# Gating a Mamba tower's y in time-major order, with gathered gate rows, a scan that writes SBUF and a new order of steps

**Trace summary.** How to read it: one execution, slowest core, us unless ns; L and a number is a source line. 1 busy time by engine, 2 the same in 40 slices (tenths; PEclk the granted TensorE clock), 3 DMA queues, 4 the chain that set the end, 5 groups by cost and what they waited for, 6 DMA issues and landing times.

```text
span 2686.2 us, 37477 instructions
## 1 busy us (share of the span) xinstructions
PE 2307.4 (86%) x12208; PEld 1649.0 (61%) x12264; DVE 2345.9 (87%) x2079; ACT 1668.6 (62%) x4387; POOL 1647.4 (61%) x1482
## 2 busy tenths in 40 slices
PE   4799988756698989889888989898889898989899
PEld 1566665544575666666666757575757575757566
DVE  4788888799999999999999999999999999999950
ACT  1566776555575766666666657575757575767542
POOL 0000000176687878787878877787878696878742
PEclk8899998956899999999999999999999999999999
DMA  3233323402020202020211111120202020202000
GB/s 111 72 111 96 110 87 122 144 27 81 16 81 24 89 23 82 32 74 32 73 47 58 56 50 63 42 87 29 87 20 85 20 85 25 81 24 81 24 1 16
DMA packets 78937, 165.68 MB, mean 62 GB/s; under 512 B 7334, under 2 KB 42790, under 8 KB 78270
## 3 DMA queue, kind: packets, MB, share of 16 engines
q1 hardware_dynamic: 56894, 138.07, 15.9%
q10 hardware_dynamic: 21888, 25.69, 2.8%
HBM read 120.66 MB, written 42.47 MB: 61 GB/s over the span
## 4 chain that ended last, share of the span: by engine, by line
PE 34%; DVE 32%; POOL 16%; issue 10%; ACT 7%; DMA 0%; DVEq 0%; ACTq 0%; SPq 0%; POOLq 0%
DVE psum L1128 21%; POOL work L565 10%; PE psum L623 8%; PE psum L719 6%; PE psum L755 5%; PE psum L707 5%; DVE work L1135 4%; ACT psum L956 3%; PE psum L725 3%; PE psum L638 3%; PE psum L645 2%; POOL work L548 2%; POOL work L551 2%; DVE work L1108 1%; DVE work L1101 1%
## 5 line engine op out<-in xcount | busy, mean ns | idle before, releaser
L565 POOL TENSOR_TENSOR work<-work 128x1024 f32<-128x1024 f32 x512 | 1212.1, 2369 | 161.4 <-DVE psum L1128 161.1
L1128 DVE TENSOR_TENSOR_SCAN psum<-psum,work 128x1024 f32<-128x1024 f32 x512 | 1172.7, 2290 | 89.7 <-ACT psum L956 76.5
L956 ACT ACTIVATE psum<-work,a_neg 128x255 f32<-128x255 f32 x2048 | 846.4, 459 | 0.1
L755 PE MATMUL psum<-ident,work 128*128 128x128 f32 x4096 | 592.5, 291 | 279.8 <-DVE work L1135 248.9
L755 PEld LDWEIGHTS psum<-ident,work 128*128 128x128 f32 x4096 | 482.3, 149 | 507.6 <-DVE work L1135 328.6
L1135 DVE TENSOR_TENSOR work<-psum,work 128x1024 f32<-128x1024 f32 x512 | 627.2, 1225 | 57.2 <-DVE psum L1128 2.8
L719 PE MATMUL psum<-work,ffw 128*128 128x256 f32 x2816 | 654.4, 380 | 0.0
L719 PEld LDWEIGHTS psum<-work,ffw 128*128 128x128 f32 x2816 | 516.6, 191 | 68.1 <-issue 8.2
L532 POOL TENSOR_TENSOR work<-work 128x512 f32<-128x512 f32 x64 | 81.4, 1273 | 511.3 <-DMA work<-chan 511.1
L725 PE MATMUL psum<-ffw,work 128*128 128x512 f32 x704 | 336.2, 612 | 0.0
L875 ACT ACTIVATE state<-psum 128x4 f32<-128x4 f32 x448 | 76.6, 171 | 357.0 <-DVE work L1135 356.7
(11 more groups left out here) (105 smaller groups left out, 1753.4 us busy)
## 6 DMA issues: line engine op xcount, KB each, us to landing
work<-bc SPq DMA_DIRECT2D x128, 512.0 KB, 3.8
work<-chan SPq DMA_DIRECT2D x64, 512.0 KB, 3.4
chan<-work ACTq DMA_DIRECT2D x16, 1024.0 KB, 6.5
chan<-work SPq DMA_DIRECT2D x16, 1024.0 KB, 6.7
work<-widx SPq DMA_DIRECT2D x33, 256.0 KB, 2.6
out<-work ACTq DMA_DIRECT2D x32, 256.0 KB, 2.0
work<-in_wT SPq DMA_DIRECT2D x1, 4096.0 KB, 13.4
work<-ids_a SPq DMA_DIRECT2D x9, 257.5 KB, 7.9
```

The lines of the kernel that those rows point to most:

```text
L565: ins = nc.gpsimd.tensor_tensor(dbu[at % ND], dtu[pair % 2][:, e % 2, :].rearrange("p (a t) -> p a t", a=1).broadcast_to([P, QN, TB]), b_r ...
L755: mm = nc.tensor.matmul(p_yt[:, e % 2, b2, :], hc[at % NG][:, i, P * b2:P * b2 + P], ident[:], is_transpose=True, start=(q % QP == 0 and i ...
L956: nc.scalar.activation(hq[at % 2][:, i, 1:TB], tiles[pair % 2][:, e % 2, 0, 1:TB], ACT.Exp, scale=a_neg[:, n:n + 1]).then_inc(da_ready, 1)
L1128: nc.vector.tensor_tensor_scan(h, h, dbu[at % ND].rearrange("p i t -> p (i t)"), 0.0, ALU.mult, ALU.add).then_inc(scanned, 1)
```

**Timings so far.**

- time, median of 3: 2683.64 us
- profiled execution, its span: 2688.01 us, 2686.2 us
- scan stage, from GpSimd's first input to VectorE's last work: 528 to 2582 us
- busy share of the span: TensorE 86%, VectorE 87%, ScalarE 62%, GpSimd 61%
- idle of VectorE before its scans, ended by ScalarE's decays: 76.5 us

**Task.**

```python
h = softmax(table)[x]                              # 512 columns
xn = rmsnorm(layernorm(h)) * norm_w
x_inner, z = split(xn @ in_proj_w.T)               # 1024 channels each
u = silu(causal_conv4(x_inner) + conv_b)
B, C, dt = u @ x_proj_w.T                          # 16 + 16 + 1
dt = softplus(dt * dt_w + dt_b)
for t:                                             # 16 states per channel
    s = exp(dt[t] * A) * s + dt[t] * u[t] * B[t]
    y[t] = sum_n(s * C[t]) + D * u[t]
h = h + layernorm(h) + (y * silu(z)) @ out_proj_w.T
g, up = layernorm(h) @ Wg.T, layernorm(h) @ Wu.T   # 1376 columns
out = h + (silu(g) * up) @ Wd.T
```

**Patch.**

- The residual rows and the silu(z) rows are stored to DRAM once. GpSimd issues an indirect DMA that gathers silu(z) rows time-major into SBUF (two a chunk), and one that gathers the residual and adds it to `h2` (two a chunk). The onehots, the `sz` steps and the residual matmuls of `op` go.
- y is multiplied by silu(z) as VectorE reads it out of `p_yt`, in place of ScalarE's copy; the transposed back result is copied by ScalarE (`ygc`).
- The scan reads decays from PSUM and writes SBUF (`hc`, now four buffers). The product by C is in place in SBUF, and is issued behind the scan of the next quad. ScalarE's state saving waits for the scan, no longer for the product.
- The normalization is a scalar_tensor_tensor with a broadcast second operand; `h2` is double-buffered and doubles as output tile (the `keep` copy goes); `th` is double-buffered.
- The plan is one list over all slots, with other lags.

```diff
+            def gather_silu_z(c):
+                if c == 0:
+                    pool.wait_ge(token_stored, 64)
+                    pool.wait_ge(token_loaded, 16)
+                else:
+                    pool.wait_ge(yts_ready, PAIRS * c)
+                for tb in range(TBB):
+                    at = TBB * c + tb
+                    nc.gpsimd.indirect_dma_start(
+                        silu_z[:, tb, :], None, token_z, bass.IndirectOffsetOnAxis(ap=token[:, at:at + 1], axis=0)
+                        ).then_inc(silu_z_loaded, 16)
+            def add_residual(c, tb):
+                pool.wait_ge(h2_copied, TBB * c + tb + 1)
+                at = TBB * c + tb
+                nc.gpsimd.indirect_dma_start(
+                    h2[c % 2][:, tb, :], None, token_r, bass.IndirectOffsetOnAxis(ap=token[:, at:at + 1], axis=0),
+                    compute_op=ALU.add).then_inc(h2_ready[tb], 16)
...
-                    nc.vector.tensor_scalar(xn2[:, n, :], h2[:, n, :], st2[:, n, 6:7], st2[:, n, 7:8],
-                                            ALU.subtract, ALU.mult).then_inc(xn2_ready, 1)
-                elif name == "onehot":
...
+                    nc.vector.scalar_tensor_tensor(
+                        out=xn2[n], in0=h2[c % 2][:, n, :], scalar=moments[n][:, 0:1],
+                        in1=moments[n][:, 1:2].broadcast_to([P, DM]), op0=ALU.subtract, op1=ALU.mult
+                        ).then_inc(xn2_ready, 1)
...
                 elif name == "fin":
-                    dve.wait_ge(filled, FILLED["yb", c, n])
...
+                    z = silu_z[:, :, 2 * P * n:2 * P * (n + 1)].rearrange("p b (e d) -> p e b d", e=2)
+                    nc.vector.tensor_tensor(yts.rearrange("p e (b d) -> p e b d", b=TBB), p_yt, z, ALU.mult
+                                            ).then_inc(yts_ready, 1)
...
-                h = hq[at % 2].rearrange("p i t -> p (i t)")
-                nc.vector.tensor_tensor_scan(h, h, dbu[at % ND].rearrange("p i t -> p (i t)"), 0.0,
+                if at >= NG:
+                    dve.wait_ge(hc_used, at - NG + 1)
+                nc.vector.tensor_tensor_scan(hc[at % NG].rearrange("p i t -> p (i t)"),
+                                             hq[at % 2].rearrange("p i t -> p (i t)"),
+                                             dbu[at % ND].rearrange("p i t -> p (i t)"), 0.0,
                                              ALU.mult, ALU.add).then_inc(scanned, 1)
...
-                nc.vector.tensor_tensor(hc[at % NG], hq[at % 2], c_rep[:, QN * g:QN * g + QN, :], ALU.mult
+                if carries(c + 1):
+                    dve.wait_ge(saved, QUADS * save_chunk(c) + q + 1)
+                nc.vector.tensor_tensor(hc[at % NG], hc[at % NG], c_rep[:, QN * g:QN * g + QN, :], ALU.mult
                                         ).then_inc(hc_ready, 1)
...
+            for at in range(SLOTS):
+                if at < QUADS * NB:
+                    scan(at)
+                for name, c, n, piece in jobs(GATING_PLAN, at):
+                    step(name, c, n)
+                if 0 < at <= QUADS * NB:
+                    times_c(at - 1)
+                for name, c, n, piece in jobs(DVE_PLAN, at):
+                    step(name, c, n)
```

More of the change, by code:

```diff
@@ L57 @@
 QP = 2 * GQ
-NG = 3
+NG = 4
 ND = 3
-SHARE = 2.93
-FIRST_FREE = [-3, -1, -2]
-GU0 = 15
+SHARE = 2.9
+TAIL_SHARE = 3.9
+WORK = 31784
 NF = 3
 LAG = 2
+TURNS = NB + LAG
 CB, CZ, CX = 0, DM, DM + DI
+GAP = 7
 CT = DM + 2 * DI
@@ L73, in quad, with put @@
     return 2 * (q // QP) + q % 2, (q % QP) // 2
+class Plan(dict):
+    def put(self, at, name, c, n, piece=0):
+        self.setdefault(at, []).append((name, c, n, piece))
 def plan():
[L92 to L119, removed]
+    pe, act, dve, gating, pool = Plan(), Plan(), Plan(), Plan(), Plan()
+    small = {}
+    for c in range(NB):
+        for p in range(PAIRS):
+            s = QUADS * c + QP * p
+            pe.put(s + QP, "yb", c, p)
+            gating.put(s + QP + 1, "fin", c, p)
+            act.put(s + QP + 4, "ygc", c, p)
+            d = s + (5 if s else 2)
+            act.put(d, "du", c, p)
+            pe.put(d, "du", c, p)
+            small[s + QP] = small.get(s + QP, 0) + 0.55
+            small[d] = small.get(d, 0) + 0.55
+        pool.put(QUADS * c + (3 if c else 0), "szg", c, 0)
@@ new lines, in plan @@
+    pieces = []
+    for k in range(1, TURNS):
+        if k - 1 < NB:
+            pieces += [("op", k - 1, tb, n) for tb in range(TBB) for n in range(ET)]
+        if k > 1:
+            pieces += [("dn", k - 2, tb, n) for tb in range(TBB) for n in range(OT)]
+        if k - 1 < NB:
+            pieces += [("gu", k - 1, o, n) for o in range(OT) for n in range(4)]
+    last, room, at, first = {}, 0.0, 0, {}
+    while pieces:
+        name, c, n, piece = pieces[0]
+        room += (SHARE if at < QUADS * NB else TAIL_SHARE) - small.get(at, 0)
+        while pieces and room > 0:
+            name, c, n, piece = pieces[0]
+            if name == "op" and at < QUADS * (c + 1):
+                break
+            if name == "gu" and n == 0 and piece == 0 and at < last["op", c, TBB - 1] + GAP:
+                break
+            pieces.pop(0)
+            pe.put(at, name, c, n, piece)
+            last[name, c, n] = at
@@ L120, in plan @@
             room -= 1
         room = min(room, 0.5)
[L122 to L140, removed]
-        else:
[L142 to L147, removed]
+        at += 1
+    for (name, c, n), s in last.items():
+        if name == "op":
+            act.put(s + 4, "h2", c, n)
+            pool.put(s + 5, "res", c, n)
+            dve.put(s + 5, "stats", c, n)
+            pool.put(s + 7, "rstd", c, n)
+            dve.put(s + 6, "norm", c, n)
+            pe.put(s + 5, "xt", c, n)
+            act.put(s + 9, "xnT", c, n)
+        elif name == "dn":
+            dve.put(s + 4, "out", c, n)
+            act.put(s + 6, "store", c, n)
+        else:
+            act.put(s + 4, "tanh", c, n)
+            pool.put(s + 6, "mid", c, n)
@@ L148 @@
+    return pe, act, dve, gating, pool
+PE_PLAN, ACT_PLAN, DVE_PLAN, GATING_PLAN, POOL_PLAN = plan()
 PARTS = {"op": ET, "dn": OT, "gu": 4}
[L149 to L164, removed]
@@ L167, in jobs @@
[L167 to L172, removed]
+SLOTS = max(max(p) for p in (PE_PLAN, ACT_PLAN, DVE_PLAN, GATING_PLAN, POOL_PLAN)) + 1
+def jobs(plan, at):
+    return plan.get(at, ())
 def when(plan, name):
-    return {(c, n): QUADS * k + q for k in range(TURNS) for q in range(QUADS)
-            for what, c, n, piece in jobs(plan, k, q) if what == name}
+    return {(c, n): at for at in plan for what, c, n, piece in plan[at] if what == name}
@@ L181, in banks @@
 def banks():
     done_with = {"op": when(ACT_PLAN, "h2"), "xt": when(ACT_PLAN, "xnT"), "gu": when(ACT_PLAN, "tanh"),
-                 "dn": when(DVE_PLAN, "out"), "yb": when(DVE_PLAN, "fin"), "sz": when(ACT_PLAN, "szc")}
+                 "dn": when(DVE_PLAN, "out"), "yb": when(ACT_PLAN, "ygc")}
     free, owner = list(range(-NF, 0)), [None] * NF
     bank, previous, count = {}, {}, {}
[L187 to L198, removed]
+    for at in range(SLOTS):
+        for name, c, n, piece in jobs(PE_PLAN, at):
+            if name == "du":
+                continue
+            use = name, c, n
+            if use not in bank:
+                b = free.index(min(free))
+                bank[use], previous[use] = b, owner[b]
+                free[b], owner[b] = done_with[name][c, n], use
+            if piece == PARTS.get(name, 1) - 1:
+                count[use] = len(count) + 1
@@ L228, in lm_tower_kernel @@
     chan = nc.dram_tensor("chan", [P, NB, ET, 2, TB], F32, kind="Internal").ap()
+    token_z = nc.dram_tensor("token_z", [V, DI], F32, kind="Internal").ap()
+    token_r = nc.dram_tensor("token_r", [V, DM], F32, kind="Internal").ap()
     bc = nc.dram_tensor("bc", [NB, 2 * NS, TB], F32, kind="Internal").ap()
@@ L240, in lm_tower_kernel @@
         outw = sb("outw", [P, ET, DM], F32)
[L241 to L244, removed]
         ident = sb("ident", [P, P], F32)
[L246 to L250, removed]
+        small = sb("small", [P, 304], F32)
+        a_neg = small[:, 0:ET * NS]
+        state = small[:, ET * NS:2 * ET * NS]
+        head = small[:, 256:256 + 2 * NS].rearrange("p (e n) -> p e n", e=2)
+        dpar = small[:, 288:288 + ET]
+        eps_e = small[:, 296:297]
+        moments = [small[:, 297 + 2 * n:299 + 2 * n] for n in range(TBB)]
+        work = sb("work", [P, WORK], F32)
         psum = ctx.enter_context(nc.psum_tensor("psum", [P, 8, 512], F32))
@@ L301, in lm_tower_kernel @@
         row_i = ra.cut([2], I32)
+        rows = ra.cut([2])
         rt = Region()
@@ L311, in lm_tower_kernel @@
         tmp = rs2.cut([2, DM])
-        lo_st = rs2.cut([3, CT], BF16)
+        lo_st = rs2.cut([3, DI], BF16)
         stt = rs2.cut([2, 16])
@@ L324, in lm_tower_kernel @@
         yg = rb.cut([ET, TB])
-        h2 = rb.cut([TBB, DM])
```

(169 more changed lines are left out.)

42 lines of the change are left out of this document (14 added, 28 removed).

**Forecast.** VectorE bounds the scan stage before; afterwards GpSimd and the product run in turn: 103 + 38 + perhaps 6 = 147 against 128.4 us a chunk, times 16 about 300 us more, so 2980 us, range 2560 to 3040 us.

**Outcome.** The edit cost 7.4% of the run time.

The kernel after takes 2881.19 us (median of 4 runs, 2879.72 to 2881.91) against 2682.43 us before (median of 4): a ratio of 1.0736, 95% interval 1.0721 to 1.0751. It is slower by 199 us.

A forecast was written before the change was run, and what follows sets the result against it.

The forecast's parts named there:

- The clue in the profile before: Scan stage: the normalization, without a PSUM operand, takes 537 to 2395 ns beside GpSimd, so the product should exclude GpSimd's multiplies too.
- the doubt that the forecast named: Strongest rival, scan stage: only the fast single-input form waits, the product overlaps GpSimd; kernel 2565 us; chance of faster 0.38.
- The hoped-for fall to 0.69 us: VectorE's normalizations, median 1.47 us, may fall to the 0.69 us of a two-input operation.
- 103 us of its own work: GpSimd's 1647.4 us in the profile before, taken per chunk.
- 38 us for the products in full: Products by C run in turn with GpSimd and add 32 x 1.2 us a chunk.
- 6 us for gathers and normalizations: Gathers and normalizations add perhaps 6 us a chunk to GpSimd's sum, by estimate.
- the case with the exclusion: Scan stage: GpSimd and the product run in turn, 147 against 128.4 us a chunk, kernel about 2980 us; chance of slower 0.60.
- the case without it: Scan stage: the product overlaps GpSimd, a chunk takes about 121 us and the kernel 2565 us; chance of faster 0.38.
- The helping terms: Scan stage: onehots (median 1.14 us) go, normalizations may fall to 0.69 us, ScalarE's decays stop waiting for the product.
- about 120 us a chunk if nothing contended: VectorE alone in the scan stage would need about 32 x 3.5 + 8 = 120 us a chunk.
- waits for ScalarE's decays: Scan stage: ScalarE's decays would stop waiting for the product; no separate size was given.

**Why the prediction was right.**

**The main cause: the product by C got both inputs from SBUF, and in that form it and GpSimd's operations run in turn.** The change moved the scan's result from PSUM to SBUF, so the product lost its PSUM operand. Beside the same multiplies and additions of GpSimd its mean rose from 1225 to 1879 ns, and GpSimd's four-element additions rose from 205 to 925 ns. With one input put back into PSUM (the decays in place of C, so the product by C is left out) and the rest of the change kept, the product took 1192 ns, the additions 211 ns, and the kernel 2533.8 us in place of 2881.2: 347 us hang on where one operand lies. The Trainium skill (SBUF — State Buffer, "SBUF: two separate sides") says that a VectorE operation with two SBUF inputs and a GpSimd operation that reads SBUF lock each other out for a whole instruction. The traces agree: a product begun inside a 2.37 us multiply ended 1.07 us after the multiply did, and an addition begun inside that product ended just behind it.

**The clue in the profile before pointed the right way, but less surely than the forecast took it.** The forecast rested on the normalization, an operation without a PSUM operand: 483 ns for its form while GpSimd is idle, 537 to 2395 ns beside it. That operation has one tensor input, not two. And not every VectorE operation without a PSUM operand waits, which the forecast passed over: the statistics of the layer norm, over the same 128x512 elements, kept their length beside GpSimd in the kernel before (ns min/median/max):

```profile
L1092 DVE BATCH_NORM_STATS2 work<-work x32: 682/685/695, 678.0 to 2607.0; 128x6 f32<-128x512 f32 x32
```

So the profile before could not settle whether the wait belongs only to the fast single-input form, the doubt that the forecast named. The product settles it: with two SBUF inputs it waits. The normalization, rewritten with two inputs, fits: with one product operand in PSUM it took 742 ns at the least and 1086 on average, with scan and product put back 743 and 1178, no better than the average of 1083 ns before. The hoped-for fall to 0.69 us did not come.

**The size: about +300 us was predicted, +199 us measured.** The forecast added up GpSimd's time for a chunk: 103 us of its own work, 38 us for the products in full, 6 us for gathers and normalizations, 147 us in all. The stage took 2260.8 us, or 141.3 us a chunk, and it splits as follows: GpSimd's own work 101.4 us (1621.6 / 16, without the tail that the 103 held), longer operations 26.4 (422 / 16), gathers 5.3 (84.4 / 16), idle 8.3. Nearly all of the 26.4 us is waiting for products, since with one product operand in PSUM it was gone but for 0.3 us a chunk (5 / 16). So the mis-sized term is the product: the forecast charged GpSimd with all 38 us of it, and GpSimd stood still for 26.4. The 8.3 us of idle time, which the sum had put at nothing, made up for part of that. The stage before took 2056.6 us, 128.5 us a chunk; it grew by 204 us, and an earlier start (7.1 us) and a shorter tail (4.2 us) take the rest of the way to 193, the difference of the two profiled executions. The range of 2560 to 3040 us held the case with the exclusion and the case without it, so that the time fell inside it says little; the direction and the mechanism are what the runs bear out.

**The helping terms were real, and sized well in total.** The forecast put VectorE at about 120 us a chunk if nothing contended, and the kernel at 2565 us. With scan and product put back and the rest of the change kept, the stage took 1926.1 us, or 120.4 us a chunk, and the kernel 2545.6 us; it also started 8.6 us earlier and had a tail 4.1 us shorter. The parts came out otherwise than forecast, so the good total is in part luck: the normalization gave nothing, and the idle time before products, 34.9 us less, had not been counted. The onehots' 41 us went, and the idle time before scans fell by 59 us: waits for ScalarE's decays fell by 72 us, and others grew a little. The forecast had these waits end because ScalarE no longer waits for the product; in this run it does wait for it, and they ended all the same. In the kernel after none of the gain shows, since GpSimd and the product, not VectorE alone, set the pace. So the change is two: a rest that is worth about 140 us, and a move of the scan's output, with the product behind it, that costs 336 us on top.

**What the move itself could have given is small.** Writing the scan to SBUF left it at 2281 ns against 2290. With the scan into SBUF, the product a quad behind and one product operand in PSUM, the kernel took 2533.8 us; with scan and product in the old form, 2545.6 us. The 12 us between them compare unlike kernels, as the first does not multiply by C. Which of the step lags, the gathers and the freed TensorE and ScalarE work ended the waits for decays was not taken apart and stays open.

**What to carry to other kernels.**

Before an operand of a VectorE operation moves from PSUM to SBUF, count its SBUF inputs and look at how busy GpSimd is beside it: with two, add the operation's length to GpSimd's time and see whether the sum still fits the period (here 103 + 38 us against 128 us a chunk; the stage came to 141). Here one PSUM operand was worth 347 us, while an SBUF output cost the scan nothing. In a trace the sign is one line whose min is the old length (1191 ns) and whose max is that plus the other engine's operations (6944 ns), and a tiny operation on the other engine that takes nearly as long as the first one's work (998 ns in the median, against 201).

**What the runs showed of the hardware beyond that.**

- In the kernel after, a waiting product did not get in between GpSimd operations that followed one another without a gap. At 531.64 us a product took 6.94 us and so ended at 538.58, after GpSimd's run of four multiplies (527.05 to 536.29) and the multiply of dt by u behind it (to 537.50); at 1672.22 us one took 5.09 us, across the rest of one multiply and the whole of the next.
- The scan reads PSUM and SBUF and, in the kernel after, writes SBUF beside a GpSimd that is nearly always busy, and its mean was 2281 ns (2290 before, 2277 with GpSimd's multiplies at half length). So the contention here is for inputs, not for the SBUF output.
- Tiny operations paid most: 448 additions on four elements cost GpSimd 322 us more than before, nearly four times the 86 us that the 512 large multiplies lost. In the timeline above the addition comes up just when a waiting product has started; their median of 998 ns, against 201 before, suggests that this is the usual case.
- An indirect gather of 128 rows kept GpSimd for 0.99 us (median; 1024 columns), and one that adds to what is there for 1.62 us (512 columns); the first kind landed 5.1 us after its issue (median).
